# A gated cross-attention and expert block: statistics regrouped, keys and queries transposed by DMA

## The diff under test

`kst` and `qst` go to `kqT` through two transposing DMAs per batch, issued by SyncE, into three slots instead of two; TensorE's `front_T` and ScalarE's `evacuate_front` go away. Loads of context and x for later batches, and the expert weights in eight pieces of two experts, are issued between these DMAs (before: all loads ahead, the weights as two transfers). In VectorE's step the statistics move from between two maxima, for batch b+3, to behind `shift_rows`, for batch b+5, and `normalise` joins them there, ahead of `evacuate_q2`; the moments move from that place to behind the token statistics. The query variance and its power on GpSimd are done for two batches at once. The attention output is written to `res` directly; its layer-norm scaling runs per group of four batches in the expert stage (GpSimd at expert 4, ScalarE at experts 12 to 15), from a power of its own, and the power in the attention step covers one column instead of two.

```diff
+            def front_T(b):
+                if b >= 2:
+                    wait_kqT(sp, b - 2)
+                if b >= KQT_SLOTS:
+                    sp.wait_ge(exp_done, NB * (b - KQT_SLOTS) + NB)
+                for a, (side, ready) in enumerate(((kst, k_ready), (qst, q_ready))):
+                    sp.wait_ge(ready, b + 1)
+                    sp.dma_start_transpose(kqT[b % KQT_SLOTS][:, a, :, :],
+                                           side[b % 2][:, :, :].rearrange("p h r -> p (h r)")).then_inc(kqT_in[b % 2], 16)
+            for b in range(2, 4):
+                load_next(b)
+            for b in range(B):
+                front_T(b)
+                load_next(2 * b + 4)
+                load_next(2 * b + 5)
+                if 5 <= b < 5 + E // 2:
+                    load_weights(2 * b - 10)
...
 (GpSimd, step)
                 if exists(-2):
-                    norms(b - 2, par)
+                    norms(b - 2)
                 if exists(2):
                     query_lo(b + 2, par)
-                if exists(-2):
-                    rescaling(b - 2, par)
...
-                if exists(3):
-                    query_scale(b + 3, 1 - par)
+                if par == 0 and exists(5):
+                    query_scales(half + 2)
...
 (GpSimd, expert group)
+                    if e == 4:
+                        if first:
+                            pool.wait_ge(tg_ready, 1)
+                            pool.wait_ge(mv2_ready, B)
+                        rescaling(n)
...
 (ScalarE, step)
-                    if i == 3 and exists(-2):
-                        residual(b - 2, par)
...
-                if exists(2):
-                    evacuate_front(b + 2, par)
...
 (ScalarE, expert group)
+                    if E - GROUP <= e:
+                        if e == E - GROUP and first:
+                            act.wait_ge(xn_ready, B)
+                        residual(n * GROUP + e - (E - GROUP))
...
 (VectorE, step)
                 if exists(1):
                     maxima(b + 1, 1 - par, 2)
-                if exists(3):
-                    statistics(b + 3, half + 1 + par, 1 - par)
                 if exists(1):
                     maxima(b + 1, 1 - par, 3)
                     shift_rows(b + 1, 1 - par)
+                if exists(5):
+                    statistics(b + 5, (b + 5) // 2, 1 - par)
                 if exists(3):
-                    moments(b + 3, 1 - par)
-                if exists(3):
-                    query_variance(b + 3, 1 - par)
+                    normalise(b + 3, 1 - par)
                 if exists(1):
                     evacuate_q2(b + 1, 1 - par)
...
                     token_statistics(b - 1, 1 - par)
-                if exists(3):
-                    normalise(b + 3, 1 - par)
+                if exists(5):
+                    moments(b + 5, 1 - par)
                 if exists(-1):
                     token_moments(b - 1, 1 - par)
                     token_variances(b - 1, 1 - par)
+                if par == 0 and exists(5):
+                    query_variances(half + 2)
...
 (TensorE, step)
                 if exists(0):
                     shifted_logits(b, par, 3)
-                if exists(2):
-                    front_T(b + 2, par)
                 if exists(-1):
                     attention_T(b - 1)
```

More of the change, by code:

```diff
@@ L39 @@
 BIG = 3e38
+KQT_SLOTS = 3
 LAG = 3
@@ L83, in flamingo_block @@
         idh = sb("idh", [S, S], F16)
-        neg_half = sb("neg_half", [S, 2])
-        var_scale = sb("var_scale", [S, 2])
-        var_shift = sb("var_shift", [S, 2])
+        neg_half = sb("neg_half", [S, GROUP])
         iota_i = sb("iota_i", [S, 1], I32)
@@ L112, in flamingo_block @@
         st1 = ring("st1_", [S, 6])
-        mv1 = ring("mv1_", [S, 2])
-        rs1 = ring("rs1_", [S, 2])
+        mv1 = sb("mv1", [S, B, 2])
+        rs1 = sb("rs1", [S, 2, B])
         qf = ring("qf", [S, D])
@@ L118, in flamingo_block @@
         vst = ring("vst", [S, H, ROWS + ROWS // 2])
-        kqT = ring("kqT", [S, 2, NB, S], F16)
+        kqT = ring("kqT", [S, 2, NB, S], F16, KQT_SLOTS)
         q2T = ring("q2T", [S, NB, S], F16)
@@ L123, in flamingo_block @@
         rden = ring("rden", [S, H])
-        x1s = ring("x1s", [S, D])
         st2 = ring("st2_", [S, 6])
[L126 to L129, removed]
+        mv2 = sb("mv2", [S, B, 2])
+        rs2 = sb("rs2", [S, 2, B])
+        ln2 = sb("ln2", [S, 2, B])
+        rescale = sb("rescale", [S, 3, B])
         xn = ring("xn", [S, D])
@@ L153, in flamingo_block @@
         p_max, p_exp = bank[0:2], bank[2:4]
-        p_kqT = bank[4][:, :].bitcast(F16)
         p_q2T = bank[5][:, :].bitcast(F16)
@@ L178, in flamingo_block @@
             "st1_ready mv1_ready var1_ready rs1_ready qf_ready qhi_ready q_ready khi_ready k_ready v_ready")
-        kqT_done, kqT_ready, mhi_ready, q2_ready, q2T_done, q2T_ready = sems(
-            "kqT_done kqT_ready mhi_ready q2_ready q2T_done q2T_ready")
+        kqT_in, mhi_ready, q2_ready, q2T_done, q2T_ready = sems(
+            "kqT_in0 mhi_ready q2_ready q2T_done q2T_ready")
+        kqT_in = (kqT_in, sem("kqT_in1"))
         max_done, max_read, exp_done, prob_ready = sems("max_done max_read exp_done prob_ready")
@@ L183, in flamingo_block @@
             "pvs_ready attT_done pv_done rden_ready att_ready x1_ready st2_ready mv2_ready var2_ready rs2_ready")
-        xn_ready, rescale_ready, res_ready, xnT_done, xnT_ready, xh_ready, xl_ready, route_done, lg_ready = sems(
-            "xn_ready rescale_ready res_ready xnT_done xnT_ready xh_ready xl_ready route_done lg_ready")
+        xn_ready, ln2_step, rescale_ready, res_ready, xnT_done, xnT_ready, xh_ready, xl_ready, route_done, lg_ready = sems(
+            "xn_ready ln2_step rescale_ready res_ready xnT_done xnT_ready xh_ready xl_ready route_done lg_ready")
         whi_ready, w1lo_ready, w2lo_ready = sems("whi_ready w1lo_ready w2lo_ready")
@@ L218, in max_row, with wait_kqT @@
             return (i + 2) % NB
+        def wait_kqT(eng, b):
+            eng.wait_ge(kqT_in[b % 2], 32 * (b // 2 + 1))
         def heads(t):
@@ L257, in _, with load_next, load_weights @@
                 sp.dma_start(dst, src).then_inc(s, 16)
[L258 to L265, removed]
+            def load_next(b):
+                if b < B:
+                    sp.wait_ge(ctx_in[b % 2], 16 * (b // 2))
+                    sp.wait_ge(x_in[b % 2], 16 * (b // 2))
+                    load(b, b % 2)
+            def load_weights(e):
+                r = slice(e, e + 2)
+                sp.dma_start(w1f[:, :].rearrange("p (e n) -> p e n", e=E)[:, r, :], w1.rearrange("e h n -> h e n")[:, r, :]).then_inc(w1_in, 16)
+                sp.dma_start(w2f[:, :].rearrange("p (e n) -> p e n", e=E)[:, r, :], w2.rearrange("e h n -> h e n")[:, r, :]).then_inc(w2_in, 16)
+            def front_T(b):
[15 more added lines that the diff above has]
+                    load_weights(2 * b - 10)
             for n in range(G):
@@ L281, in _, with query_scales, norms, rescaling @@
                                     pattern=[[-1, S]], channel_multiplier=1).then_inc(id_ready, 1)
[L283 to L288, removed]
-                pool.wait_ge(var2_ready, b + 1)
[L291 to L300, removed]
+            def query_scales(pair):
+                r = slice(2 * pair, 2 * pair + 2)
+                pool.wait_ge(var1_ready, pair + 1)
+                nc.gpsimd.tensor_tensor(rs1[:, 1, r], rs1[:, 0, r], neg_half[:, 0:2], ALU.pow).then_inc(rs1_ready, 1)
+            def norms(b):
+                pool.wait_ge(var2_ready, b + 1)
+                nc.gpsimd.tensor_tensor(rs2[:, 1, b:b + 1], rs2[:, 0, b:b + 1], neg_half[:, 0:1], ALU.pow).then_inc(rs2_ready, 1)
+            def rescaling(n):
+                r = slice(GROUP * n, GROUP * n + GROUP)
+                steps = 3 * n
+                nc.gpsimd.tensor_scalar(ln2[:, 0, r], mv2[:, r, 1], EPS, None, ALU.add).then_inc(ln2_step, 1)
+                pool.wait_ge(ln2_step, steps + 1)
+                nc.gpsimd.tensor_tensor(ln2[:, 1, r], ln2[:, 0, r], neg_half[:, :], ALU.pow).then_inc(ln2_step, 1)
+                pool.wait_ge(ln2_step, steps + 2)
+                nc.gpsimd.tensor_scalar(rescale[:, 0, r], ln2[:, 1, r], tg[:, 1:2], 1.0, ALU.mult, ALU.add)
+                nc.gpsimd.tensor_tensor(rescale[:, 2, r], ln2[:, 1, r], mv2[:, r, 0], ALU.mult).then_inc(ln2_step, 1)
+                pool.wait_ge(ln2_step, steps + 3)
+                nc.gpsimd.tensor_scalar(rescale[:, 1, r], rescale[:, 2, r], neg_tg[:, :], None, ALU.mult).then_inc(rescale_ready, 1)
             def query_lo(b, par):
@@ L317, in expert_lo @@
                                         ALU.subtract).then_inc(w1lo_ready, 1)
-            for b in range(2):
-                query_scale(b, b)
+            query_scales(0)
             for b in range(2):
@@ L329, in _ @@
                                         pattern=[[-1, E], [0, I]], channel_multiplier=1).then_inc(sel_step, 1)
```

(77 more changed lines are left out.)

## What the kernel has to compute

```python
# x: (16, 128, 128), ctx: (16, 128, 256); 16 heads of 8
Q = split_heads(layernorm(x), 16) * 8 ** -0.5
K, V = split(ctx, 2, axis=2)                    # also split into heads
logits = einsum('bhqd,bhkd->bhqk', Q, K) + key_bias + MASK * (1 - valid)
x = x + tanh(g0) * merge_heads(softmax(logits) @ V)

y = layernorm(x)
xn = y * rsqrt(mean(y * y) + EPS) * norm_scale
gate = softmax over the top 4 of 16 of (xn @ wg + bg)
h = einsum('th,ehd->etd', xn, w1) + b1          # 16 experts, clipped SiLU gate
x = x + tanh(g1) * (y + sum over e of gate[e] * (act(h[e]) @ w2[e] + b2[e]))
```

## Baseline

| | before |
|---|---|
| median of 3 runs | 292.76 us (292.0 to 293.51) |
| profiled execution | 291.93 us, span 290.1 us |
| busy share of the span | PE 84%, VectorE 85%, ScalarE 64%, GpSimd 47% |
| chain that ended last | PE 60%, VectorE 26%, issue 7%, GpSimd 4% |
| from 56 to 72 us (16 us) | PE 12.37 us busy, VectorE 14.49, ScalarE 12.42, GpSimd 6.03 |
| from 152 to 290 us (138 us) | PE 131.47 us busy, VectorE 123.23, ScalarE 80.88, GpSimd 74.51 |

### Its profile

One profiled execution on the slowest core, in us unless ns is written; L12 is line 12 of the kernel. 1 busy time (PEld: TensorE's weight loads), 2 busy tenths in 40 slices (PEclk: granted clock), 3 DMA queues, 4 the chain that ended last, 5 costly groups with the idle time before them and its releaser, 6 DMA issues.

```text
span 290.1 us, 5882 instructions
## 1 busy us (share of the span) xinstructions
PE 243.2 (84%) x1978; PEld 131.1 (45%) x1978; DVE 247.5 (85%) x648; ACT 186.5 (64%) x378; POOL 136.7 (47%) x188
## 2 busy tenths in 40 slices
PE   0558778878889897856699999999999999999992
PEld 0345455555556664534234344444444444444430
DVE  5867888999998887486999999899998999989981
ACT  3457777888887876536889866556564565645551
POOL 2941333444443332236277775545554455444641
PEclk9999777777775757555999999999999999999998
DMA  3558700000000000000000000010000100001001
GB/s 74 171 144 260 232 1 2 3 3 0 2 3 2 1 2 0 2 1 0 0 2 1 1 2 1 0 38 0 1 0 3 36 0 0 2 0 37 2 0 36
DMA packets 10445, 7.77 MB, mean 27 GB/s; under 512 B 1664, under 2 KB 9904, under 8 KB 10416
## 3 DMA queue, kind: packets, MB, share of 16 engines
q1 hardware_dynamic: 9840, 7.39, 8.9%
q10 hardware_dynamic: 576, 0.01, 0.1%
HBM read 6.35 MB, written 1.05 MB: 26 GB/s over the span
## 4 chain that ended last, share of the span: by engine, by line
PE 60%; DVE 26%; issue 7%; POOL 4%; DMA 1%; ACT 1%; POOLq 0%; DVEq 0%
PE bank L960 11%; PE bank L962 11%; PE bank L961 11%; PE bank L874 6%; PE bank L827 4%; PE bank L838 4%; DVE bank L576 4%; PE bank L983 4%; DVE bank L794 3%; DVE gated L798 3%; PE bank L848 3%; DVE q2T L624 2%; PE bank L883 2%; DVE x1s L603 2%; DVE bank L595 2%
## 5 line engine op out<-in xcount | busy, mean ns | idle before, releaser
L357 POOL TENSOR_TENSOR hidl<-hid,hidh 128x512 f16<-128x512 f32 x64 | 74.1, 1158 | 65.7 <-ACT hidh L493 65.7
L507 ACT ACTIVATE silu<-bank,b1a 128x512 f32<-128x512 f32 x64 | 43.7, 683 | 40.3 <-PE bank L962 40.0
L794 DVE TENSOR_SCALAR bank<-bank,b1b 128x512 f32<-128x512 f32 x64 | 48.3, 754 | 6.0 <-PE bank L962 3.7
L960 PE MATMUL bank<-xh,w1h 128*128 128x512 f16 x128 | 49.0, 383 | 3.0 <-DVE hid L803 2.4
L402 ACT ACTIVATE prob<-bank 128x512 f32<-128x512 f32 x64 | 38.0, 594 | 17.7 <-PE bank L859 17.4
L961 PE MATMUL bank<-xh,w1l 128*128 128x512 f16 x128 | 48.8, 381 | 0.0
L962 PE MATMUL bank<-xl,w1h 128*128 128x512 f16 x128 | 48.8, 381 | 0.0
L493 ACT ACTIVATE hidh<-hid 128x512 f16<-128x512 f32 x64 | 40.2, 629 | 12.1 <-DVE hid L803 11.3
L576 DVE TENSOR_REDUCE bank<-bank 128x4 f32<-128x512 f32 x64 | 44.0, 693 | 3.3 <-PE bank L838 3.1
L803 DVE SCALAR_TENSOR_TENSOR hid<-bank,gated 128x512 f32<-128x512 f32 x64 | 44.3, 692 | 2.2
L798 DVE SCALAR_TENSOR_TENSOR gated<-silu,bank 128x512 f32<-128x512 f32 x64 | 43.3, 676 | 0.0
(11 more groups left out here) (120 smaller groups left out, 408.7 us busy)
## 6 DMA issues: line engine op xcount, KB each, us to landing
call<-in_ctx_dram SPq DMA_DIRECT2D x16, 128.0 KB, 2.1
w1f<-in_L_ffn_w_dram SPq DMA_DIRECT2D x1, 2048.0 KB, 9.2
xall<-in_x_dram SPq DMA_DIRECT2D x16, 64.0 KB, 2.1
out_dram<-outb SPq DMA_DIRECT2D x4, 256.0 KB, 2.6
b2r<-in_L_ffn_b_dram SPq DMA_DIRECT2D x2, 8.0 KB, 3.0
len_i<-in_itok_Bx_dram ACTq DMA_DIRECT2D x1, 8.0 KB, 3.1
kb<-in_L_xattn_b_dram ACTq DMA_DIRECT2D x1, 0.5 KB, 3.2
gx<-in_g_xattn_dram ACTq DMA_DIRECT2D x1, 0.5 KB, 4.0
```

The lines of the kernel that those rows point to most:

```text
L357: nc.gpsimd.tensor_tensor(hidl[e % HID_SLOTS][:, :], hid[e % 2][:, :], hidh[e % HID_SLOTS][:, :], ALU.subtract).then_inc(hidl_ready, 1)
L507: nc.scalar.activation(silu[e % 2][:, :], p_ha[e % 2][:, :], ACT.Silu, bias=b1a[:, e:e + 1], scale=ALPHA / W_SCALE).then_inc(silu_ready, 1)
L794: nc.vector.tensor_scalar(p_hb[par][:, :], p_hb[par][:, :], b1b[:, e:e + 1], W_SCALE * (1.0 - LIMIT), ALU.add, ALU.max).then_inc(lin_ready, 1)
L960: nc.tensor.matmul(dst, wh, ah, start=start, stop=False)
```

## Timing with the edit

The kernel now needs 1.5% more time.

The kernel after took 297.8 us (median of 4 runs, 297.52 to 298.13) against 292.38 us before (4 runs, 291.86 to 293.51): a ratio of 1.0154, with a 95% interval of 1.0116 to 1.0192. It is slower by 1.5%.

The account below looks back on a forecast made before the run. VectorE was taken to close the attention loop. Its 3.5 us gain, against about 1 us at the start and 0 to 0.5 us in the expert stage, was given as net -2.7 us: 290.0 us, range 284.5 to 298.

Parts of the forecast that it names:

- taking the transposes away gives almost nothing by itself: Attention step: TensorE's key and query transposes end before the shifted rows are ready, so removing them alone gains almost nothing.
- VectorE's gain: Attention step: statistics and normalise move into VectorE's idle gap; 2.1 to 5.7 us saved over 13 batches, 3.5 taken.
- the forecast 0.16: VectorE's run-up to the first maximum of a step: shrinks by 0.33 - 0.17 = 0.16 us.
- The further 0.28 us ahead of the fourth maximum: VectorE's stretch before the fourth maximum: up to 0.28 us shorter per step, as far as TensorE's logits come early enough.
- The start: Start of the kernel: the first two batches wait for two transfers, costing about 1 us, an estimate.
- The named way to a slower time: Attention: two transposing transfers over 5 us lose about 0.5 us in each of 14 steps, about 298 us; slower by over 0.5%: 0.33.
- The expert stage: Residual's scaling moves to engines with slack there; five small GpSimd operations per group cost perhaps nothing, perhaps 0.5 us.

## Afterwards

### Why the prediction was wrong

**Main cause of the slower time.** With keys and queries transposed by DMA, TensorE lost eight matmuls per step and stayed at its low clock level (1.2 GHz) through the whole attention stage: a matmul that weights the values took 421 ns in the mean between 36 and 146 us, where it had taken 361, and none took under 392, where some had gone down to 269. A step with all of them slow takes 7.05 us, in the kernel before as well, but there only two steps were like that and eleven took 6.6 to 6.8 us; with all of them fast it takes about 6.55. The numbers that show it: with 28 of the 32 transposing transfers left out, the kernel took 297.54 us, and the clock rose in none of 4 runs; with the real transposes put back on TensorE beside that, read by nobody, it rose in 10 of 10 and the kernel took 295.41 us. With four wide matmuls per step added on TensorE instead, whose result nobody reads, and the transfers kept, it took 289.58 us where the kernel after took 297.8, and those same matmuls took 297 ns in the median instead of 421. The Trainium skill, in "TensorE: Matmul & The Clock Gate", Part 1: The HAM clock gate, has the low level as the default that activity releases; these traces agree, 421 ns without the added work and 297 with it.

Of the 6.0 us between the two profiled spans, 3.5 us came in the 14 steps, and 0.44 us of that is one wait for a transfer. The other 3 us or so are put down to the clock, as a step with all groups slow takes 7.05 us in both kernels. The later start took 1.9 us and the part behind the last step 0.6.

**The step that failed: "taking the transposes away gives almost nothing by itself".** The prediction argued that they are over before VectorE's shifted rows are ready. On the path that is right: with the transposes and their copy put back on TensorE and ScalarE, steps at the low level took 7.05 us, as without them. But they also were work for TensorE's clock, and the prediction counted only what they held up. The granted clock in attention was in the table of before (0.79 and 0.61), and no term of the sum asked what removing work would do to it.

**VectorE's gain, forecast as 3.5 us over 13 batches, was not there.** From the transposes of the shifted queries to the next batch's first maximum it took 2.79 us before (48.04 to 50.83) and 2.74 us after (64.97 to 67.71): 0.05 us instead of the forecast 0.16, as `normalise`, 330 ns long, had cost that place only 0.24 us (from its start to that of the next instruction, 50.24 to 50.48), and the moments came in. The further 0.28 us ahead of the fourth maximum could not be had either. In the kernel before, the statistics there filled a wait for TensorE: they ended at 53.53 us, and the last of the logits that the maximum reads at 53.54.

```profile
53.23 0.31 PE L838 MATMUL bank<-kqT 27*128 27x128 f16 x1
...
53.25 0.28 DVE L537 BATCH_NORM_STATS2 st<-xall 128x6 f32<-128x128 f32 x1
...
53.57 0.70 DVE L576 TENSOR_REDUCE bank<-bank 128x4 f32<-128x512 f32 x1
```

With them gone, the time turned into a wait for TensorE's logits: VectorE's idle time before the maxima rose from 1.4 to 6.1 us between 36 and 146 us. The 14 steps together grew by 3.5 us. The forecast's sum also does not come out: 3.5 us less 1 us and less 0 to 0.5 us leave 2.0 to 2.5 us, not 2.7.

**The start was mis-sized, and for the wrong reason: 1 us forecast for the two transfers, 1.9 us measured** (second batch's copy of q2T at 21.96 and at 23.85 us). With the transposes put back on TensorE it was at 23.44 us, and with the transfers kept and wide matmuls added at 23.46: the transfers showed no cost there. The 0.4 us above these two goes with the first `normalise`, at 8.09 us against 7.68 and 7.70; the second batch's statistics waited 0.59 us for its x, against 0.15 and 0.18. What the trace suggests for the other 1.5 us, and no run isolated, is the query scale, now one operation for two batches: in those two runs too the first `normalise` starts 0.9 us later than before (6.81 us), behind a power that waits for the second batch's statistics as well.

**The named way to a slower time gave the right number by luck.** The prediction said about 298 us if the two transfers took over 5 us, with about 0.5 us lost in each of 14 steps. That happened in one step: there the pair took 5.1 us from its first issue to its last landing (54.32 to 59.46 us), and the step took 7.49 us, 0.44 more than its neighbours. In most others the pair took about 3.7 us, the second issued 1.2 us behind the first and landing 2.5 us later. With 28 of the 32 transfers left out the kernel still took 297.54 us. And 14 times 0.5 us on the time before would have been about 300 us, not 298. The transfers are a second cost that grows when TensorE has its transposes back: with these added as idle work, leaving the transfers out made the kernel 1.8 us faster by the medians (297.22 to 295.41), part of which is one run of four that stayed at the low clock.

**The expert stage**, forecast at 0 to 0.5 us more, cost 0.6 us from the last copy of q2T to the end of the span, the end of attention included. With the transposes put back on TensorE it was there too (174.1 us, as in the kernel after), so it is not the transfers; no run isolated it further.

**What stays open.** What it takes to raise the clock is not settled. Without the transposes it rose in none of 8 runs (the kernel after, and the same without 28 of its transposing DMAs), with eight transposes of the identity added in 2 of 4, with eight of the real data in 3 of 4 and, without the DMAs, in 10 of 10; with the four wide matmuls in 4 of 4, and with the transposes back on TensorE and in use in 9 of 10. Why the runs that had both transposes and transfers gained so little when it did rise is shown only in part. Their profiled executions, at the low level, lost about 1.4 us (identity) and 1.7 us (real data) in two or three steps of 7.2 to 8.4 us, in which TensorE's logits waited for the query's transfer; no risen execution of theirs was profiled.

### What to carry to other kernels

Before work is taken off TensorE in a stage in which its clock goes up and down, ask whether that work is what brings it up: in a stage with gaps, a matmul that waits for nobody can be worth more than the time it takes. Compare what one and the same matmul takes before and after; busy share and the clock reading alone pointed the wrong way here. An instruction moved into an engine's gap pays only if that engine closes the loop in the new kernel too.

### What the runs showed that was not expected

- The granted clock reads 1.00 until the first recorded change, though the matmuls run at the low level: with the transposes put back on TensorE it read 1.00 from 42 to 46 us, and all groups of the weighted values before 45.37 us took 1.08 us. The Trainium skill, in "TensorE: Matmul & The Clock Gate", Part 1: The HAM clock gate, warns that recorded clock events are not always reliable; this case agrees for the reading ahead of the first event, 1.00 beside groups of 1.08 us through the attention stage of the kernel after.
- One and the same kernel spreads with its clock: in 13 runs of the kernel before, 292.16 us at a mean reading of 0.855 and 294.61 to 294.82 us at 0.943 to 0.955. With the transposes put back on TensorE it was 293.29 us at 0.855 and 297.02 us at 0.994.
- In the kernel after, a transposing DMA keeps SyncE's queue busy for 1.2 to 1.8 us to issue (1.78 and 1.26 us for the pair issued at 61.49 us), while a plain load in the same stretch took about 0.5 us; so the query's transfer of a batch is issued more than 1.2 us behind the key's.
